# The first unit's score maxima: masks added on VectorE instead of TensorE

**Profiler page.** The page is one execution under the profiler, slowest core; times in us unless marked ns, Lnnn a source line. Parts: engine busy times, 40 slices in busy tenths (PEclk is TensorE's granted clock), DMA queues, the critical chain, the costliest instruction groups (busy, mean ns, idle before and its releaser), DMA issues.

```text
span 131.3 us, 2883 instructions; the slowest of 8 cores (129.1 to 131.3 us)
## 1 busy us (share of the span) xinstructions
PE 124.4 (95%) x1023; PEld 107.8 (82%) x1023; DVE 90.9 (69%) x241; ACT 85.8 (65%) x182; POOL 40.0 (30%) x71
## 2 busy tenths in 40 slices
PE   5997999999999999999999999999999998999982
PEld 4765799899999999999998869869877877777741
DVE  0376999899765678788756677869968777781122
ACT  4114694987620768742698893877886968689830
POOL 4243047259387788400005982000030000000000
PEclk9999999999999999999999995999999999999998
DMA  3899998000000019974860165965300000000002
GB/s 75 191 283 332 281 335 285 16 0 2 0 5 0 0 56 307 281 185 127 204 182 22 34 180 135 228 162 150 93 3 5 0 0 5 0 0 0 5 0 80
DMA packets 7247, 13.95 MB, mean 106 GB/s; under 512 B 1354, under 2 KB 3250, under 8 KB 7106
## 3 DMA queue, kind: packets, MB, share of 16 engines
q1 hardware_dynamic: 6930, 13.66, 37.8%
q10 hardware_dynamic: 304, 0.12, 0.6%
HBM read 7.35 MB, written 1.74 MB: 69 GB/s over the span
## 4 chain that ended last, share of the span: by engine, by line
PE 82%; DVE 5%; DMA 5%; issue 2%; POOL 1%; ACT 1%; SPq 1%; DVEq 0%; ACTq 0%
PE banks L1158 79%; DMA x_tok<-x_dram 5%; POOL ln L710 1%; DVE stats L887 1%; PE banks L1393 1%; ACT experts L538 1%; PE banks L1254 1%; PE banks L1386 1%; DVE moments L866 1%; DVE x_tok L990 0%; DVE xn L882 0%; DVE actT L1005 0%; DVE x_tok L1134 0%; DVE ln L868 0%; DVE xst L882 0%
## 5 line engine op out<-in xcount | busy, mean ns | idle before, releaser
L538 ACT ACTIVATE experts<-banks 128x512 f32<-128x512 f32 x48 | 27.1, 600 | 6.3 <-PE banks L1158 5.3
L1093 DVE TENSOR_REDUCE mx<-banks 128x2 f32<-128x768 f32 x28 | 25.7, 952 | 6.9 <-PE banks L1158 6.7
L617 ACT ACTIVATE sil<-banks,pack 128x384 f32<-128x384 f32 (+1 forms) x32 | 16.7, 527 | 18.4 <-PE banks L1158 18.3
L1158 PE MATMUL banks<-xh,W1s 128*128 128x384 f32 (+1 forms) x128 | 25.7, 322 | 0.3 <-DVE actT L1005 0.2
L1005 DVE SCALAR_TENSOR_TENSOR actT<-banks,pack,sil 128x384 f32<-128x384 f32 (+1 forms) x32 | 17.3, 549 | 6.4 <-ACT sil L617 6.0
L1158 PEld LDWEIGHTS banks<-xh,W1s 128*128 128x128 f32 x128 | 19.6, 190 | 1.2 <-ACT xh L488 0.5
L1158 PE MATMUL banks<-experts,actT 128*128 128x128 f32 x160 | 20.5, 275 | 0.0
L1158 PEld LDWEIGHTS banks<-experts,actT 128*128 128x128 f32 x160 | 19.4, 192 | 0.0
L1158 PE MATMUL banks<-xl,W1s 128*128 128x384 f32 (+1 forms) x64 | 14.7, 312 | 0.4 <-DVE xl L899 0.4
L990 DVE SCALAR_TENSOR_TENSOR x_tok<-banks,w,x_tok 128x128 f32<-128x128 f32 x40 | 11.8, 346 | 3.6 <-PE banks L1158 2.7
L1158 PE MATMUL banks<-experts,vaug 128*32 128x128 f32 (+1 forms) x256 | 12.9, 330 | 0.0
(11 more groups left out here) (217 smaller groups left out, 204.1 us busy)
## 6 DMA issues: line engine op xcount, KB each, us to landing
experts<-experts_dram SPq DMA_DIRECT2D x7, 384.0 KB, 11.4
qp<-qp SPq DMA_DIRECT2D x1, 1792.0 KB, 8.3
W1s<-kz SPq DMA_DIRECT2D x2, 624.0 KB
pack<-pack_dram SPq DMA_DIRECT2D x1, 1028.0 KB, 15.3
W1s<-kz SPq DMA_DIRECT2D x2, 432.0 KB
W1s<-k_held SPq DMA_DIRECT2D x4, 144.0 KB
pack<-pack_dram SPq DMA_DIRECT2D x1, 544.0 KB, 9.3
W1s<-kz SPq DMA_DIRECT2D x2, 192.0 KB
```

What stands on the lines that cost most here:

```text
L538: S.activation(pT[:, n % 8, :], bank[score_bank(n)[0]], ACT.Exp).then_inc(p_ready, 1)
L617: S.activation(sil[:, u % 2, 0:n], bank[2 * (u % 2)][:, 0:n], ACT.Silu, bias=b1[:, j, e:e + 1]).then_inc(sil_ready, 1)
L1093: V.tensor_reduce(best, scores.rearrange("p (k r n) -> p r k n", k=3, r=2), AX.XY, ALU.max).then_inc(a_used, 1)
L1158: return pe.matmul(o, l, r_, start=first, stop=last, **k)
```

**Old kernel.**

- time, median of 2 runs: 133.06 us (132.78 to 133.33)
- the profiled execution's own time: 133.07 us
- its span on the slowest core (core 2): 131.3 us
- spans of the 8 cores: 129.1 to 131.3 us
- TensorE busy: 124.4 us, 95%
- VectorE busy: 90.9 us, 69%
- ScalarE busy: 85.8 us, 65%
- GpSimd busy: 40.0 us, 30%

**Computes.**

```python
w = jnp.einsum('bhnqd,bhnkd->bhnqk', fq, fk) * scale + fmask   # fmask: 0 or -10000
w = jax.nn.softmax(w, axis=-1)
o1 = jnp.einsum('bhnqk,bhnkd->bhnqd', w, fv)
```

**Modification.** The eight mask products of the first unit are gone. VectorE adds the mask itself: in place of one reduction over two heads, each head has one `tensor_tensor_reduce`, which adds the mask tile (in SBUF) to the scores (in PSUM), writes the sums to a scratch part of pT that is not in use yet, and takes their maximum. The mask tile is plain float32 and its first two ranges change places, so that the two strided key ranges, which are neighbours in k0, are one product of 256 columns in place of two of 128. TensorE no longer waits for the masks and VectorE does.

```diff
--- before.py
+++ after.py
@@ -244,7 +244,7 @@
         bplain, rowmul, rowadd = sb("bplain", [P, 2]), sb("rowmul", [P, 1]), sb("rowadd", [P, GH])
         bqs, bl, lowq = sb("bqs", [P, 2]), sb("bl", [P, 2]), sb("lowq", [P, 1])
         aT, G = sb("aT", [P, 2, D]), sb("G", [P, D])
-        maskr = sb("maskr", [P, 2, KW], F32R)
+        maskr = sb("maskr", [P, 2, KW])
         bvT, shift = sb("bvT", [P, 1]), sb("shift", [P, D])
         twice = sb("twice", [P, 2])
 
@@ -786,14 +786,14 @@
 
             def masks():
 
-                link(G_.memset(maskr[:, :, :].bitcast(F32), 0.0))
-                link(select(maskr[:, :, 0:NG], ALU.is_ge, MASK, -(ST - 1), 1, [[P, 2], [-ST, NG]]))
-                link(G_.tensor_tensor(maskr[:, :, NG:2 * NG], ones[:, 0:2 * NG].rearrange("p (t k) -> p t k", t=2),
+                link(G_.memset(maskr[:, :, :], 0.0))
+                link(select(maskr[:, :, NG:2 * NG], ALU.is_ge, MASK, -(ST - 1), 1, [[P, 2], [-ST, NG]]))
+                link(G_.tensor_tensor(maskr[:, :, 0:NG], ones[:, 0:2 * NG].rearrange("p (t k) -> p t k", t=2),
                                       e_["otherm"].unsqueeze(2).broadcast_to([P, 2, NG]), ALU.mult))
                 near = maskr[:, :, 2 * NG:KW]
                 link(select(near, ALU.is_ge, MASK, 0, 1, [[0, 2], [-1, P]]))
                 for lo, other in ((0, 64), (64, 0)):
-                    link(G_.memset(near[lo:lo + 64, :, other:other + 64].bitcast(F32), FAR))
+                    link(G_.memset(near[lo:lo + 64, :, other:other + 64], FAR))
                 pool.sem_inc(mask_ready, 1)
 
             row_factors()
@@ -1087,7 +1087,11 @@
                     dve.wait_ge(a_ps, n + 1)
                     lo, best = AB[n % 2][0], mx[:, g % 2, i // 2, 2 * (i % 2):2 * (i % 2) + 2]
                     if n < STRIPS:
-                        V.tensor_reduce(best, banks[:, lo:lo + 2, 0:KW], AX.X, ALU.max).then_inc(a_used, 1)
+                        dve.wait_ge(mask_ready, 1)
+                        for m in range(2):
+                            last = V.tensor_tensor_reduce(pT[:, 2 * n + m, 0:KW], banks[:, lo + m, 0:KW], maskr[:, i // 2, :], 1.0,
+                                                          FAR * 2.0, ALU.add, ALU.max, best[:, m:m + 1])
+                        last.then_inc(a_used, 1)
                     else:
                         scores = banks[:, lo:lo + 2, :].rearrange("p b n -> p (b n)")[:, 0:3 * PW]
                         V.tensor_reduce(best, scores.rearrange("p (k r n) -> p r k n", k=3, r=2),
@@ -1293,20 +1297,13 @@
                     if n < STRIPS:
                         busy(BESIDE[n], AB[n % 2][0])
                         if n == 0:
-                            pe.wait_ge(mask_ready, 1)
-                            pe.wait_ge(identr_ready, 1)
-                        for m in range(2):
-                            mm(bank[AB[n % 2][m]][:, 0:KW], identr[:, :], maskr[:, tile, :], True, False,
-                               skip_group_check=True)
-                        if n == 0:
                             pe.wait_ge(qk_ready, 2)
                             pe.wait_ge(k0_ready, 2)
-                        for k, keys in enumerate((slice(TOK, KC), slice(OWN, TOK), tiles[tile])):
+                        for to, keys in ((slice(0, 2 * P), slice(OWN, KC)), (slice(2 * P, KW), tiles[tile])):
                             for m in range(2):
                                 r = 2 * (i % 2) + m
                                 rows = slice(32 * r, 32 * r + 32)
-                                last = mm(bank[AB[n % 2][m]][:, k * P:(k + 1) * P], q0[rows, tiles[tile]],
-                                          k0[rows, keys], False, k == 2, skip_group_check=True)
+                                last = mm(bank[AB[n % 2][m]][:, to], q0[rows, tiles[tile]], k0[rows, keys])
                         last.then_inc(a_ps, 1)
                         return
                     if n == 4:
```

**Forecast.** VectorE was taken to set the first unit's pace: 0.8 us added there less 0.45 us given back, about 0.4 us later, plus 0.1 to 0.2 us for the clock, gave likeliest 133.6 us, range 132.5 to 135.2.

**After the run.** The edit cost 1.2% of the run time.

The changed kernel took 134.67 us (133.62 to 135.22, 11 runs), the kernel before 133.13 us (132.32 to 133.56, 10 runs). The ratio is 1.0117, 95% interval 1.0087 to 1.0147: about 1.55 us slower. The profiled execution took 135.06 us, with a span of 133.2 us on its slowest core, core 7.

The account below looks back on a forecast made before the run.

Parts of the forecast that it names:

- the sum: Whole kernel: 0.8 us added on VectorE less 0.45 given back, about 0.4 us later, plus 0.1 to 0.2 for the clock.
- VectorE sets the pace of the first unit: First unit's maxima, 76.12 to 80.38 us on core 2: TensorE looks busy, but VectorE sets the pace.
- What the removal gives back: First unit without mask products: two VectorE waits, 0.35 us, and perhaps 0.1 us ahead of the first maximum.
- a fused instruction costs 0.58 us: First unit's maxima on VectorE: 0.484 us plus an estimated 0.1 us to take out the maximum; a pair 1.17 us.
- the nearest row: Profile row for a VectorE two-operand operation with a source in PSUM, 0.484 us, taken for the fused instruction over 384 columns.
- The 0.8 us: First unit on VectorE: fused pairs of 1.17 us instead of 0.98 with its gap, 0.8 us more over four pairs.
- the clock costs 0.1 to 0.2 us: Half clock around 79 to 83 us: 0.1 to 0.2 us added, the slowest core having fallen already.
- more cores would fall: TensorE does 2.4 us less and idles more, so more cores than 2, 3 and 4 fall to half clock.
- a longer fall into the dense work: Half clock lasting into the dense work after 84 us: another microsecond on some runs.

**Why the prediction was only partly right.**

The prediction was 133.6 us, in a range of 132.5 to 135.2 us, likeliest within 2%; it came to 134.67 us, 1.2% over the kernel before. The range and the direction held. Of the sum, two terms were mis-sized in opposite directions, and they hid each other in part; that the likeliest time came out only 1.1 us off is luck to that extent.

**The main cause.** The change makes the kernel slower because TensorE, relieved of eight mask products, stands idle for up to 0.8 us at a time while VectorE finds the first unit's maxima, and its granted clock then falls to half (1.2 GHz) on more cores and for longer, into the dense work behind. On the slowest core TensorE was busy for 2.41 us of 76 to 80 us in place of 3.97, and was at half clock up to about 88 us; the stretch from the first unit's product with its maxima to the second unit's took 7.82 us, where a core at full clock had taken 5.25 us. With eight products of the same size put back ahead of the scores as filler whose results nobody reads, the kernel took 133.38 us, 0.9997 of the kernel before; with the same filler put where TensorE only waits, 132.90 us, 0.9942 (0.9901 to 0.9983). The Trainium skill, "TensorE: Matmul & The Clock Gate", Part 1 on the clock gate, says that the throttled state is the default and that activity releases it to 2.4 GHz. The trace agrees: core 7's clock came back to full in the dense work, at about 88 us, and with the filler one core of 80 had a mean clock under 0.979, without it 61 of 96.

**That VectorE sets the pace of the first unit** was right. The changed kernel's TensorE waits for it in every later step, by 0.27 to 0.81 us.

**What the removal gives back**, 0.35 us of VectorE's waits and 0.1 us ahead of the first maximum, was right on the core that it was read from: VectorE ran its eight instructions in one piece, 3.91 us in place of 4.26, and its wait for the first scores fell from 0.47 to 0.36 us. That core ran in part at half clock, though; on cores at full clock the kernel before needed 4.14 us, and only 0.24 us could be had.

**That a fused instruction costs 0.58 us**, 0.484 us of the nearest row and 0.1 us for taking out the maximum, so that VectorE needs 0.8 us more, was wrong. They start 0.48 us apart; the read-out of the maximum, 0.08 us, runs beside the next one. Two heads take 0.96 us as they did in one reduction. The 0.8 us were none, and on the slowest cores compared the product with the maxima came 4.97 us after the first maximum's start in place of 5.15, not later. There were two slips. One was to pay for the read-out, which hides behind the next instruction. The other was the row: 0.484 us was the mean of a 384-column operation of 0.553 us and a 256-column one of 0.414 us. The fused instruction over 384 columns is as long as the former, 0.554 us, and the next one starts before it ends; that 0.484 us is so near to the 0.48 us from start to start is chance. Between pairs the fused form did have a price where TensorE waited for them: with the mask products kept, the product with the maxima came 0.18 us later than before at full clock.

**That the clock costs 0.1 to 0.2 us, as the slowest core has fallen already**, was wrong, and by the most. It was forecast that more cores would fall, and they did, all eight of the profiled ones against three. But a longer fall into the dense work, put down as a thing of some runs, was the rule: in 11 of 12 runs the slowest core had a mean clock of 0.957 to 0.959, against 0.983 in the profile before. Cores under 0.966 had a mean span of 132.7 us, those of the same kernel between 0.979 and 0.99 had 130.6 us, so the longer fall is worth about 2.1 us on the core that has it. Such a fall was on 24 of 96 cores, but the time is the slowest of eight cores, and only one of the 12 executions had none. Adding it by its chance on one core was the error.

**The sum** was 0.5 us of loss, 0.4 from VectorE and the rest from the clock. Measured was 1.5 us. An estimate of its parts is minus 0.3 us from VectorE (0.1 us ahead of the first maximum and 0.18 us behind it) and plus 1.8 us from the clock, which is what is left.

**What stays open.** What exactly makes a core fall does not show in its busy time or its waits alone. Three of eight cores of the kernel before fell as well, with TensorE busy for 3.96 or 3.97 us of 76 to 80 us and without a recorded wait there; with the filler in the wait none of eight fell at 3.69 to 3.73 us. The fused instructions alone, with the mask products kept, made the kernel 0.6% slower (0.24 to 0.96%): 0.18 us of it is the later product with the maxima, and with it went clocks that fell in a few more cores, 10 of 80 against none of 152, for which no reason was found. Half the filler set the clocks in between (mean 0.981; 0.974 without filler, 0.994 with all) but gave no measurable gain in four runs. VectorE's lead of 0.23 us with the filler in the wait does not show clearly in the spans of cores at full clock (130.23 us against 130.25 and 130.38). TensorE's removal alone, with VectorE's plain reduction kept, was not run, since the masks must come from somewhere.

**What to carry to other kernels.**

Work taken from an engine that waits for another one gives at most the wait back, and on TensorE it can cost what follows. Before mask or other small products are moved off it, read the granted clock of the stretch on every core; here three of eight cores already fell before the change, and all eight after it. If the work is moved all the same, try filler products where TensorE only waits, into a bank that nobody uses, and not between the wait and the work that the wait holds: here that was the difference between 0.9997 and 0.9942 of the kernel before. Count a risk that each core runs by the slowest of all cores, and compare cores of equal clock to see what a change is worth apart from it. Where a group of a profile holds several sizes, take the size that you need and not the group's mean.

**What the hardware showed that was not expected.**

- On the slowest core the clock fell although no wait of TensorE in the stretch was over 0.81 us. The Trainium skill, "TensorE: Matmul & The Clock Gate", in the section on a second failure mode, tells of short idle times between groups of matmuls that make the clock swing; the trace agrees, with waits of 0.33, 0.81, 0.51 and 0.27 us on the core that fell longest.
- One and the same program on eight cores in one execution had falls of very different length: in 80 to 84 us core 7 was granted 0.50 and core 6 0.82, and their spans were 133.2 and 129.7 us. In the kernel before, cores 2 and 6 were both busy for 3.66 us of 72 to 76 us and started the first maximum within 0.1 us of each other, yet core 2 was granted 0.70 in 80 to 84 us and core 6 1.00.
- The fused add-and-maximum over 384 columns from PSUM and SBUF goes at 0.48 us from start to start, level with half of a plain reduction of 768 columns from PSUM (0.958 us); one alone takes 0.554 us, as a plain two-operand operation of 384 columns does (0.553 us). It is recorded as two instructions, the operation and a read of the accumulator of 0.08 us. The Trainium skill, "VectorE: DVE Perf Modes", in the section on two Vector instructions with no wait between them, says that an operation with an accumulator output is two instructions; the trace agrees.
